# Remainders first on GpSimd, a second h2 buffer, and unsplit fp32 products for the last two tiles

### Which function is being tuned?

```python
hid = silu(x_tok @ W_h.T + b_h)                   # 512 wide
h   = hid @ W_o.T + b_o + x_tok @ W_r.T + b_r     # 256 wide
n   = layernorm(h)
q, k, v = (n per head of 16) @ Wq.T, Wk.T, Wv.T   # 16 heads
h   = h + (softmax(q k.T / sqrt(256)) v) @ W_out.T + b_out   # 64 tokens a sequence
h   = h + real(ifft(fft(layernorm(h)) @ w)) + bias           # w complex, 256x256
```

### Which lines change?

GpSimd's step makes the side remainder and the attention remainder directly after the placed copy, and then deviation and bias. h2 has two buffers, so that VectorE's residual waits for the bias sum of the tile two before it. For tiles 14 and 15, projection and frequency mixing are two unsplit fp32 matmuls each on full-precision weights, which ScalarE copies from PSUM once; their remainders, and the leading copies, are not made.

```diff
@@ -26,6 +26,8 @@
 GROUP = 4
 HALF = D // P
 QUADS = 4
+WHOLE_ON = 14
+WHOLE_SIDE = 14
 EPS = 1e-5
@@ -102,6 +104,8 @@
         halfway = sb("halfway", [P, 2, D])
         halfway_stats = sb("halfway_stats", [P, 2, 6])
         halfway_mv = sb("halfway_mv", [P, 2, 2])
+        value_whole = sb("value_whole", [P, HALF, D])
+        mix_whole = sb("mix_whole", [P, HALF, D])
         mix_hi = sb("mix_hi", [P, HALF, D], F32R)
         mix_lo = sb("mix_lo", [P, HALF, D], F32R)
         bout_bc = sb("bout_bc", [P, D])
@@ -147,7 +151,7 @@
         side_lo = sb("side_lo", [P, D], F32R)
         hb_all = sb("hb_all", [P, T, D])
-        h2 = sb("h2", [P, D])
+        h2 = [sb(f"h2_{i}", [P, D]) for i in range(2)]
         h2b = [sb(f"h2b{i}", [P, D]) for i in range(2)]
         stats2 = sb("stats2", [P, 6])
         mv2 = sb("mv2", [P, 2])
@@ -206,6 +210,8 @@
         side_hi_set, side_lo_set = sem("side_hi_set"), sem("side_lo_set")
         on_hi_set, on_lo_set = sem("on_hi_set"), sem("on_lo_set")
         value_led, mix_led = sem("value_led"), sem("mix_led")
+        value_kept = sem("value_kept")
+        mix_kept = sem("mix_kept")
         pv_done, on_set = sem("pv_done"), sem("on_set")
         proj_done, h2_done = sem("proj_done"), sem("h2_done")
         stats2_done, mv2_done, ve2_done, rstd2_done = sem("stats2_done"), sem("mv2_done"), sem("ve2_done"), sem("rstd2_done")
@@ -366,9 +372,12 @@
             def copy_side(t):
                 act.wait_ge(side_turned, t + 1)
-                nc.scalar.activation(side_hi[:], bank[SIDE_BANK][:, D:2 * D], ACT.Copy).then_inc(side_hi_set, 1)
-                if t >= 1:
+                if t < WHOLE_SIDE:
+                    nc.scalar.activation(side_hi[:], bank[SIDE_BANK][:, D:2 * D], ACT.Copy).then_inc(side_hi_set, 1)
+                if t >= 1 and t - 1 < WHOLE_SIDE:
                     act.wait_ge(side_lo_set, t)
+                elif t >= 1:
+                    act.wait_ge(freq_done, t)
                 nc.scalar.activation(sideT[:], bank[SIDE_BANK][:, D:2 * D], ACT.Copy).then_inc(side_copied, 1)
             def lead_on(t):
@@ -379,6 +388,8 @@
                 act.wait_ge(mixw_done, HALF)
                 nc.scalar.activation(mix_hi[:].rearrange("p c n -> p (c n)"), bank[MIXW_BANK][:], ACT.Copy,
                                      scale=1.0 / D).then_inc(mix_led, 1)
+                nc.scalar.activation(mix_whole[:].rearrange("p c n -> p (c n)"), bank[MIXW_BANK][:], ACT.Copy,
+                                     scale=1.0 / D).then_inc(mix_kept, 1)
             def step(i):
                 if i + 1 < T:
@@ -388,17 +399,24 @@
                 if i + 3 < T:
                     copy_xT(i + 3)
                     copy_xzT(i + 3)
-                if i < T:
+                if i < WHOLE_ON:
                     lead_on(i)
                 if i + 1 < T:
                     exponent(i + 1)
                 if i + 3 < T:
                     copy_q(i + 3)
+            def keep_value_weights():
+                act.wait_ge(value_copied, 1)
+                nc.scalar.activation(value_whole[:].rearrange("p c n -> p (c n)"), bank[VALUE_BANK][:],
+                                     ACT.Copy).then_inc(value_kept, 1)
+
             for t in range(3, T):
                 silu(t, t % 2)
                 if t == T // 2 + 1:
                     copy_xT(0)
+                if t == T - 4:
+                    keep_value_weights()
                 if t == T // 2 + 3:
                     copy_q(0)
                 if t == T // 2 + 4:
@@ -496,7 +514,7 @@
                 if t >= 2:
                     pool.wait_ge(y_set, t - 1)
                 pool.wait_ge(h2_done, t + 1)
-                nc.gpsimd.tensor_tensor(h2b[t % 2][:], h2[:], fbias_bc[:], ALU.add).then_inc(h2b_done, 1)
+                nc.gpsimd.tensor_tensor(h2b[t % 2][:], h2[t % 2][:], fbias_bc[:], ALU.add).then_inc(h2b_done, 1)
             def normalize(t):
                 pool.wait_ge(shift1_done, t // GROUP + 1)
@@ -522,12 +540,16 @@
             def step(i):
                 if i + 2 < T:
                     place_same(i + 2)
-                if i >= 1:
+                if 1 <= i <= WHOLE_SIDE:
+                    split_side(i - 1)
+                if i < WHOLE_ON:
+                    split_on(i)
+                if i == T:
                     add_bias(i - 1)
-                    split_side(i - 1)
                     inv_std2(i - 1)
-                if i < T:
-                    split_on(i)
+                elif i >= 1:
+                    inv_std2(i - 1)
+                    add_bias(i - 1)
                 if EARLY + i < T:
                     residual_bias(EARLY + i)
                 if i + 4 < T:
@@ -673,6 +695,7 @@
             def split_mix_weights():
                 dve.wait_ge(mix_led, 1)
+                dve.wait_ge(mix_kept, 1)
                 nc.vector.scalar_tensor_tensor(mix_lo[:].rearrange("p c n -> p (c n)"), bank[MIXW_BANK][:], 1.0 / D,
                                                mix_hi[:].rearrange("p c n -> p (c n)").bitcast(F32),
                                                ALU.mult, ALU.subtract).then_inc(mixw_copied, 1)
@@ -741,8 +764,10 @@
                                     inv_sum[:].rearrange("p c e -> p (c e)").unsqueeze(2).to_broadcast([P, D // HD, HD])
                                     ).then_inc(inv_spread, 1)
                 dve.wait_ge(inv_spread, t + 1)
-                if t >= 1:
+                if t >= 1 and t - 1 < WHOLE_ON:
                     dve.wait_ge(on_lo_set, t)
+                elif t >= 1:
+                    dve.wait_ge(proj_done, t)
                 nc.vector.tensor_tensor(onT[:].rearrange("p a t -> p (a t)"), bank[PV_BANK][:, 0:D],
                                         inv_rows[:], ALU.mult).then_inc(on_set, 1)
@@ -756,15 +781,15 @@
                                                ALU.mult, ALU.add).then_inc(y_set, 1)
             def residual(t):
-                if t >= 1:
-                    dve.wait_ge(h2b_done, t)
+                if t >= 2:
+                    dve.wait_ge(h2b_done, t - 1)
                 dve.wait_ge(hb_done, t + 1)
                 dve.wait_ge(proj_done, t + 1)
-                nc.vector.tensor_tensor(h2[:], bank[PROJ_BANK][:, 0:D], hb_all[:, t, :], ALU.add).then_inc(h2_done, 1)
+                nc.vector.tensor_tensor(h2[t % 2][:], bank[PROJ_BANK][:, 0:D], hb_all[:, t, :], ALU.add).then_inc(h2_done, 1)
             def variance2(t):
                 dve.wait_ge(h2_done, t + 1)
-                nc.vector.bn_stats(stats2[:], h2[:]).then_inc(stats2_done, 1)
+                nc.vector.bn_stats(stats2[:], h2[t % 2][:]).then_inc(stats2_done, 1)
                 dve.wait_ge(stats2_done, t + 1)
                 nc.vector.bn_aggr(mv2[:], stats2[:]).then_inc(mv2_done, 1)
                 dve.wait_ge(mv2_done, t + 1)
@@ -947,7 +972,7 @@
                 pe.wait_ge(h2_done, t + 1)
                 for half in range(HALF):
                     last = pe.transpose(bank[SIDE_BANK][:, D + half * P:D + (half + 1) * P],
-                                        h2[:, half * P:(half + 1) * P], ident[:])
+                                        h2[t % 2][:, half * P:(half + 1) * P], ident[:])
                 last.then_inc(side_turned, 1)
             def weigh(t):
@@ -971,6 +996,12 @@
                 pe.wait_ge(side_copied, t + 1)
                 if t >= 1:
                     pe.wait_ge(y_set, t)
+                if t >= WHOLE_SIDE:
+                    for half in range(HALF):
+                        last = pe.matmul(bank[FREQ_BANK][:, D:2 * D], sideT[:, half * P:(half + 1) * P], mix_whole[:, half, :],
+                                         start=(half == 0), stop=(half == HALF - 1))
+                    last.then_inc(freq_done, 1)
+                    return
                 for half in range(HALF):
                     for w in (mix_hi, mix_lo):
                         pe.matmul(bank[FREQ_BANK][:, D:2 * D], side_hi[:, half * P:(half + 1) * P], w[:, half, :],
@@ -982,9 +1013,16 @@
                 last.then_inc(freq_done, 1)
             def project(t):
-                pe.wait_ge(on_hi_set, t + 1)
                 if t == 0:
                     pe.wait_ge(mixw_copied, 1)
+                if t >= WHOLE_ON:
+                    pe.wait_ge(on_set, t + 1)
+                    for half in range(HALF):
+                        last = pe.matmul(bank[PROJ_BANK][:, 0:D], onT[:, half, :], value_whole[:, half, :],
+                                         start=(half == 0), stop=(half == HALF - 1))
+                    last.then_inc(proj_done, 1)
+                    return
+                pe.wait_ge(on_hi_set, t + 1)
                 for half in range(HALF):
                     for w in (value_hi, value_lo):
                         pe.matmul(bank[PROJ_BANK][:, 0:D], on_hi[:, half, :], w[:, half, :],
@@ -1075,7 +1113,7 @@
                     turn_x(2)
                 if t == T - 1:
                     pe.wait_ge(silu_done, T)
```

(2 more changed lines are left out.)

### What does the profiler show before the change?

One profiled execution on the slowest core, in us unless ns is written; L12 is line 12 of the kernel. 1 busy time (PEld: TensorE's weight loads), 2 busy tenths in 40 slices (PEclk: granted clock), 3 DMA queues, 4 the chain that ended last, 5 costly groups with the idle time before them and its releaser, 6 DMA issues.

```text
span 151.2 us, 6117 instructions
## 1 busy us (share of the span) xinstructions
PE 135.0 (89%) x2442; PEld 115.7 (77%) x2442; DVE 116.7 (77%) x350; ACT 88.6 (59%) x250; POOL 91.8 (61%) x164
## 2 busy tenths in 40 slices
PE   0099999999998999899999999999999999998742
PEld 0099999999897886787878878888888888876531
DVE  0747956889968469999898898898898988894731
ACT  3477576667877475654747747747747747544210
POOL 6020999996030036979778775856857757545551
PEclk9999999999999999999999999999999999999975
DMA  4556000020000010020211202212202203210111
GB/s 62 168 151 242 4 0 0 0 32 9 2 0 4 4 20 12 10 55 6 54 39 22 56 33 24 58 30 29 56 18 41 55 1 56 52 16 32 35 35 35
DMA packets 24492, 5.89 MB, mean 39 GB/s; under 512 B 20368, under 2 KB 24208, under 8 KB 24464
## 3 DMA queue, kind: packets, MB, share of 16 engines
q1 hardware_dynamic: 24176, 5.40, 16.7%
q10 hardware_dynamic: 288, 0.10, 0.3%
HBM read 2.35 MB, written 2.10 MB: 29 GB/s over the span
## 4 chain that ended last, share of the span: by engine, by line
PE 65%; DVE 12%; POOL 8%; issue 6%; DMA 4%; ACT 2%; SPq 0%; ACTq 0%; POOLq 0%; DVEq 0%
PE bank L921 8%; PE bank L862 6%; PE bank L907 6%; PE bank L976 5%; PE bank L960 5%; PE bank L965 4%; PE bank L994 4%; PE bank L990 3%; PE bank L949 3%; PE bank L866 3%; POOL on_lo L520 2%; DMA xs<-in_x 2%; PE bank L849 2%; DVE hid_lo L609 2%; PE bank L980 2%
## 5 line engine op out<-in xcount | busy, mean ns | idle before, releaser
L721 DVE TENSOR_REDUCE rowmax<-bank 128x4 f32<-128x256 f32 x64 | 22.7, 418 | 6.4 <-ACT pT L365 6.2
L479 POOL TENSOR_SCALAR xblk<-xh,parity_sb 128x128 f32<-128x128 f32 x32 | 11.5, 371 | 18.1 <-PE bank L965 18.1
L365 ACT ACTIVATE pT<-bank 128x256 f32<-128x256 f32 x64 | 19.4, 390 | 2.1 <-PE bank L934 2.1
L921 PE MATMUL bank<-qT,xzT 32*128 32x64 f32 x512 | 17.9, 276 | 0.0
L921 PEld LDWEIGHTS bank<-qT,xzT 32*128 32x128 f32 x512 | 15.7, 186 | 2.7 <-issue 2.7
L609 DVE TENSOR_TENSOR hid_lo<-hidT,hid_hi 128x512 fp32r<-128x512 f32 x16 | 12.2, 763 | 5.6 <-ACT hidT L332 5.5
L360 ACT ACTIVATE maxT<-bank 128x128 fp32r<-128x128 f32 x16 | 4.4, 277 | 18.0 <-PE bank L943 18.0
L507 POOL TENSOR_SCALAR xh<-h_all,rstd,shift 128x256 f32<-128x256 f32 x16 | 9.2, 578 | 8.2 <-DMA xblk<-xh 7.6
L499 POOL TENSOR_TENSOR h2b<-h,fbias_bc 128x256 f32<-128x256 f32 x16 | 11.6, 727 | 4.0 <-DVE h L763 4.0
L355 ACT ACTIVATE qT<-bank 128x256 f32<-128x256 f32 x16 | 6.2, 388 | 12.9 <-PE bank L1014 12.9
L514 POOL TENSOR_TENSOR side_lo<-sideT,side_hi 128x256 fp32r<-128x256 f32 x16 | 11.7, 731 | 2.2 <-ACT sideT L372 2.2
(11 more groups left out here) (146 smaller groups left out, 395.0 us busy)
## 6 DMA issues: line engine op xcount, KB each, us to landing
out<-y SPq DMA_DIRECT2D x16, 128.0 KB, 1.7
xblk<-xh SPq DMA_DIRECT2D x32, 32.0 KB, 2.4
wo_raw<-in_W_o SPq DMA_DIRECT2D x1, 512.0 KB, 3.8
wout_raw<-in_W_out SPq DMA_DIRECT2D x1, 256.0 KB, 2.9
fr<-in_wr SPq DMA_DIRECT2D x1, 256.0 KB, 4.4
fi<-in_wi SPq DMA_DIRECT2D x1, 256.0 KB, 4.4
xs<-in_x SPq DMA_DIRECT2D x1, 128.0 KB, 3.3
minus_raw<-in_minus_rows SPq DMA_DIRECT2D x1, 128.0 KB, 2.1
```

Source lines behind the costliest of these rows:

```text
L365: nc.scalar.activation(pT[:, j, :], bank[j][:, D:2 * D], ACT.Exp).then_inc(exp_done, 1)
L721: nc.vector.tensor_reduce(rowmax[:, j, :], bank[j][:, 0:D].rearrange("p (h k) -> p h k", k=TOK), AX_X, ALU.max).then_inc(max_done, 1)
L921: pe.matmul(bank[j][:, at0:at0 + TOK], xzT[t % 3][rows32, 2 * half + b, :, :].rearrange("p e k -> p (e k)"), qT[t % 3][rows32, half, TOK * ...
```

### How fast was the old version?

| | before |
|---|---|
| profiled execution's time | 153.03 us |
| its span | 151.2 us |
| TensorE matmul busy | 135.0 us (89%) |
| VectorE busy | 116.7 us (77%) |
| GpSimd busy | 91.8 us (61%) |
| ScalarE busy | 88.6 us (59%) |
| mean granted TensorE clock | 0.981 |

### What happened to the run time?

Run time went down by 2.7%.

The changed kernel takes 149.1 us, the median of 4 runs (148.72 to 149.34), against 153.06 us for the kernel before on the same chip (4 runs, 152.68 to 153.43). The ratio is 0.9729 with a 95% interval of [0.9702, 0.9756]: about 4.0 us less. The time forecast was 147.9 us in a range of 146.7 to 149.5.

A forecast was written before the change was run, and what follows sets the result against it. The prediction took TensorE's pace to bound the loop, with waits mainly for GpSimd, and latency to bound the tail. Gains of 1.5 + 0.5 + 2.9 = 4.9 us gave 147.9 us, range 146.7 to 149.5.

The forecast's parts named there:

- the tail: Last two tiles to last output: without on_lo waits and remainders, the last output at 148.54 comes 2.9 us earlier.
- projection without a wait: Tail: tile 14's projection can begin at 137.35 and end near 138.35 instead of 139.37.
- weighing and division earlier: Tail: they follow tile 14's projection, then tile 15's projection, ending near 142.1 instead of 144.74, 2.6 us.
- one ScalarE copy less: Tail, ahead of the last mix: one ScalarE copy fewer gives 0.3 us more.
- the last mixing: End of the tail: at the lower clock the unsplit last mix gives perhaps nothing.
- The first two tiles: Tiles of 6.48 us: with both remainders first neither product waits, 0.7 to 0.8 us each, 1.5 us together.
- the steady ones: Eleven steady tiles: on_lo remainder ends only some 0.04 us too late, so about 0.5 us gained.
- VectorE has about 0.4 us of slack in a tile and doesn't stop this: Steady tiles: VectorE's slack of about 0.4 us a tile was taken to allow the 0.5 us gain.
- The way to the other side that was named: Bias last delays the normalized tile; fourteen tiles losing 0.4 us each would give 153.6 us; chance of slower 0.02.
- The price of unsplit products: Last two tiles: two fp32 products take 0.86 us against about 0.72 split, so TensorE pays 0.14 us each.

### Why was the prediction right on the time, and where its terms were off?

**The cause of the gain.** The change saved 4.0 us (153.06 to 149.1 us), and 3.3 of them come from the tail: from the thirteenth of the sixteen transpositions of h2, which open the tiles' steps, to the last output's start it took 18.98 us before and 15.66 us after. There TensorE had stood 0.68 and 0.87 us for the remainder that GpSimd made behind bias sum and deviation. Either half of the change removes that. With all tiles split and only the new order the tail took 17.39 us, and the kernel 150.82 us against 153.45 of the kernel before beside it; with GpSimd's old order and the last two tiles unsplit the tail took 15.76 us, and the kernel 149.94 us. So the unsplit products are the larger half, 3.2 us of tail without the new order, and the two halves overlap: the new order adds only 0.1 us to them in the tail. In the 3.2 us are 0.5 us of a last product at full clock, which the new order alone doesn't bring.

**The tail, forecast at 2.9 us, gave 3.3.** The steps were as forecast: projection without a wait, weighing and division earlier, one ScalarE copy less. Up to the end of the last projection that gave 2.4 us where 2.6 had been forecast, and from there to the last mixing 0.5 where it had been 0.3. The term that was too small is the last mixing, for which the forecast took the lower clock and no gain. Before, it ran from 146.75 to 148.40 us, 1.65 us, with a mean granted clock of 0.50, which is 1.2 GHz. After, it took 1.12 us at 2.4 GHz. TensorE's idle stretches ahead of it had become shorter: in the 5 us ahead of the last mixing it had been busy for 2.70 us, and after for 3.43. With all tiles split and the new order it was busy for 2.74 us there, and the mixing took 1.65 us again; with the old order and the last two tiles unsplit it was busy for 3.43 us, and the mixing took 1.13 us. A kernel with a single h2 buffer, where TensorE stood 1.38 us for the last residual, was busy for 2.67 us and had the lower level for part of that product, 1.80 us. These 0.5 us were not foreseen, and without them the time would have been about 149.6 us (an estimate, 149.1 and 0.53), just outside the range of 146.7 to 149.5. That it lay inside is in part luck.

**The first two tiles, forecast at 1.5 us, gave 0.7, and the steady ones, forecast at 0.5 us, gave -0.1.** The forecast saw that the remainders came too late and that they would be in time, and so they are: TensorE's wait for them is gone. The step that failed is "VectorE has about 0.4 us of slack in a tile and doesn't stop this". It counted VectorE's idle time and took its durations for fixed. With deviation and bias sum now behind the remainders, GpSimd's next operation, the residual bias, starts 4.68 us into a tile's step instead of 3.85, and VectorE subtracts the row maxima at 4.83 us. The subtraction of 16 columns, 0.18 us alone, takes 0.61 to 0.66 us in the first five tiles and 0.44 to 0.45 us in four later ones; it was 0.26 us in the third to fifth before. It ends with the GpSimd operation that was running, in the fourth tile at 82.68 us behind 82.65. The residual is next on VectorE, and TensorE's next transposition waits for it. Three tiles that took 5.75 us each take 5.92, and lose 0.5 us together. Of the next seven tiles the four with a long subtraction take 5.75 to 5.78 us, about as before, and the three without take 5.58 to 5.61. The second tile gains 0.04 instead of 0.7: there cast and subtraction had been held before too (0.71 and 0.49 us, and 0.45 and 0.66 after), and with TensorE's wait for the remainder gone VectorE's list sets the pace.

That the held subtraction is the cause, and not in the main that GpSimd or VectorE had too much to do, is shown by the kernel that keeps the row maxima in PSUM. Its lists are the same, yet the subtraction takes 0.17 us in every tile, inside GpSimd operations too. The twelve tiles, from the first to the thirteenth transposition of h2, then take 68.06 us; they took 69.98 in the changed kernel and 70.56 in the kernel before. The kernel takes 147.79 us, where the changed one would be at 149.3. Of the 2.0 us that the forecast gave to these tiles the change as made got 0.6, and with the maxima in PSUM 2.5. Since the kernel before had long subtractions too, a part of these 2.5 us may not belong to the new order; the maxima in PSUM with the old order were not measured.

The Trainium skill's page "SBUF — State Buffer", section "Who interferes with whom", says that a VectorE instruction with two inputs in SBUF contends with a GpSimd instruction that reads SBUF. That page of the Trainium skill says in its section "Summary: rules for kernel authors" that the second of the two to issue is fully blocked until the first finishes. The traces agree: in the changed kernel the subtraction begins at 82.07 us inside a GpSimd sum that ends at 82.65, and ends at 82.68. With one input in PSUM it takes 0.17 us. The kernel before had 0.65 and 0.49 us for this subtraction in its first two tiles; this could have been read ahead of the forecast.

**The way to the other side that was named** was a normalized tile that comes too late for TensorE, at 0.4 us a tile. It did not come about in the changed kernel, where TensorE never waited for it: in the fourth tile it was ready at 77.27 us and its transposition began at 77.60. Only with the maxima in PSUM did the second and the third tile reach it: their transpositions began 0.06 us after GpSimd had finished.

**The price of unsplit products** was forecast at 0.14 us each over a split one of 0.72 us. Two of them in a row started 0.97 us apart, so it is about 0.25 us, and it is hidden in the waits that they remove.

**The second h2 buffer** was given no term of its own. It is worth about 0.6 us by the times: with one buffer the kernel took 149.89 us, 0.9764 of the kernel before in place of 0.9729, though the intervals of the two (0.974 to 0.9788 and 0.9702 to 0.9756) overlap. The traces show where it lies. The last residual waits 1.35 us for the bias sum that now comes last on GpSimd, which costs 0.8 us, and the last product then takes 1.80 us instead of 1.12. The twelve tiles before took 69.68 us, no more than with two.

### What carries over to other kernels?

When operations of GpSimd are moved, look at what VectorE does in the new place, and above all at short operations there with all inputs in SBUF: one of 0.18 us took as long as the GpSimd operation beside it had left. Such an operation can be freed by putting one of its inputs in PSUM. And where a pipeline drains, a product that costs TensorE more but needs no helper engine's remainder can be the shorter path, while two cures for the same wait don't add up.

### What was not expected of the hardware?

Held time shows as busy time of VectorE, not as a wait: VectorE's busy time rose from 116.7 to 117.8 us with the same 350 instructions, and no idle time ahead of the subtraction points to GpSimd. The sign is the spread of one group, 0.174 to 0.658 us for the same 128x16 subtraction. The cast ahead of it, from fp32 to fp32r and with its one input in SBUF, was long too in one tile, 0.45 us, and took 0.17 us in every tile with that input in PSUM. Where it collides differs between nearly equal programs: the ninth of the sixteen subtractions took 0.45 us in the changed kernel and 0.17 us in the one with all tiles split, and the seven tile steps that follow the fifth came out between 5.58 and 5.79 us in both.
